# Query, key and value projections as one-pass products of high and low parts

**Trace summary.** How to read it: one execution, slowest core, us unless ns; L and a number is a source line. 1 busy time by engine, 2 the same in 40 slices (tenths; PEclk the granted TensorE clock), 3 DMA queues, 4 the chain that set the end, 5 groups by cost and what they waited for, 6 DMA issues and landing times. The chain is left out here.

```text
span 958.3 us, 15051 instructions
## 1 busy us (share of the span) xinstructions
PE 746.7 (78%) x4892; PEld 476.4 (50%) x4892; DVE 544.8 (57%) x1262; ACT 425.9 (44%) x934; POOL 400.1 (42%) x607
## 2 busy tenths in 40 slices
PE   4678889888998898888875858697783399999920
PEld 2243455445554454454542424343773388888820
DVE  4244576667766576666763613636772166666645
ACT  1111364454544454445642544534761266666610
POOL 2312343454353434444331333645777244444410
PEclk9977899999998999999997988978897599999965
DMA  7381655346452555436463008030000123323269
GB/s 246 85 159 34 122 92 96 75 95 119 72 111 73 106 90 101 83 68 117 68 120 146 3 1 261 2 123 33 26 24 25 44 84 95 94 87 97 84 221 332
DMA packets 82356, 93.78 MB, mean 98 GB/s; under 512 B 39087, under 2 KB 71000, under 8 KB 79082
## 3 DMA queue, kind: packets, MB, share of 16 engines
q1 hardware_dynamic: 69482, 76.69, 35.0%
q0 software_dynamic: 5504, 11.54, 3.4%
q10 hardware_dynamic: 7296, 4.59, 1.6%
HBM read 61.73 MB, written 30.67 MB: 96 GB/s over the span
## 5 line engine op out<-in xcount | busy, mean ns | idle before, releaser
L585 ACT ACTIVATE probs_t<-t_b 128x512 f32<-128x512 f32 (+1 forms) x384 | 179.6, 527 | 187.3 <-PE t_b L474 186.7
L659 DVE TENSOR_REDUCE nmax<-s_b 128x1 f32<-128x512 f32 (+3 forms) x512 | 212.9, 477 | 42.5 <-PE s_b L460 42.5
L1383 PE MATMUL ebank<-ew_hi,split 128*128 (+1 forms) x624 | 151.5, 306 | 12.5 <-DVE x L1557 6.4
L456 PE MATMUL s_b<-ks,qs 96*128 96x512 bf16 (+3 forms) x512 | 143.9, 310 | 6.7 <-DVE nmax L659 3.9
L474 PE MATMUL t_b<-qs,ks 99*128 99x512 bf16 (+3 forms) x512 | 132.6, 304 | 12.1 <-DMA qs<-shift_p 10.4
L419 POOL TENSOR_SCALAR_AFFINE_SELECT probs_t<-probs_t 128x384 f32<-128x384 f32 x128 | 66.7, 521 | 178.2 <-ACT probs_t L585 177.4
L498 PE MATMUL ot_b<-probs_t,vh 128*32 128x512 f32 (+3 forms) x1024 | 97.1, 531 | 39.2 <-POOL probs_t L422 22.4
L1383 PEld LDWEIGHTS ebank<-ew_hi,split 128*128 128x128 f32 (+1 forms) x624 | 108.3, 192 | 30.1 <-issue 20.1
L1360 POOL DMA_INDIRECT yr_d<-arena x72 | 69.0, 959 | 98.1 <-DVE arena L1587 96.0
L460 PE MATMUL s_b<-causal,ident_b 128*128 128x128 bf16 x512 | 101.4, 224 | 0.0
L498 PEld LDWEIGHTS ot_b<-probs_t,vh 128*32 128x32 f32 x1024 | 39.1, 127 | 100.3 <-issue 93.8
(11 more groups left out here) (190 smaller groups left out, 1267.7 us busy)
## 6 DMA issues: line engine op xcount, KB each, us to landing
stack_d<-arena SPq DMA_DIRECT2D x16, 768.0 KB, 3.8
qs<-stack_d SPq DMA_DIRECT2D x96, 128.0 KB, 4.4
arena<-yr_d SPq DMA_DIRECT2D x16, 512.0 KB, 10.5
arena<-in_w_dram SPq DMA_DIRECT2D x9, 704.0 KB, 4.4
ks<-stack_d SPq DMA_DIRECT2D x16, 384.0 KB, 7.8
arena<-disp_d SPq DMA_DIRECT2D x36, 128.0 KB, 2.6
arena<-in_x_t_dram SPq DMA_DIRECT2D x8, 512.0 KB, 9.8
ks<-stack_d SPq DMA_DIRECT2D x16, 256.0 KB, 8.6
```

The lines of the kernel that those rows point to most:

```text
L456: nc.tensor.matmul(s_b[u][:, at:at + (qt + 1) * P], qs[0:KROWS, ring(g), g % HALF, qt * P:(qt + 1) * P], ks[0:KROWS, ring(g), g % HALF, 0: ...
L585: nc.scalar.activation(probs_t[:, group % 2, g % GH, u * S:u * S + m], t_b[u][:, 0:m], ACT.Exp).then_inc(exp_done, 1)
L659: v.tensor_reduce(nmax[:, g // GH % 2, g % GH * NQ + qt:g % GH * NQ + qt + 1], s_b[u][:, at:at + (qt + 1) * P], AX_X, ALU.max, negate=True ...
L1383: last = nc.tensor.matmul(y_b(n), h(c, m), w[0:m, bass.ds(e, 1), c, :].rearrange("p a n -> p (a n)"), start=c == 0 and i == 0, stop=c == F ...
```

**Old kernel.**

- Time, median of 3 runs: 957.93 us (951.26 to 965.64)
- Profiled execution: its own time, its span: 960.13 us, 958.3 us
- Granted TensorE clock, mean (1 is 2.4 GHz): 0.892
- Busy over the span: PE, weight loads, DVE, ACT, POOL: 78%, 50%, 57%, 44%, 42%
- Busy from 120 to 504 us: PE: 336.8 of 384 us

**Reference program.**

```python
cond = x + relu(x @ w_down(cond_512)) @ w_up(cond_512)
xn = layernorm(cond) * gamma + beta
q, k, v = split(einsum('bne,fe->bnf', xn, w_qkv), 3)     # 256 features each, 16 heads of 16
attn = softmax(causal(q * 16**-0.5 @ k.T))               # 512 x 512 a head
x = x + attn @ v
x = x + ffn(cond2(x, cond_512))     # a layer with weights made from cond_512, then 8 routed experts and a shared one
```

**Modification.** Each product of the weights wqkv with the normalised rows xnt becomes three products of type fp32r: high by high, low weights by high rows, high weights by low rows. ScalarE writes the rounded high part of the rows from PSUM in an activation of its own, ahead of the one that writes xnt; GpSimd subtracts it from xnt for the low part. The same is done once for the weights, in XT0 of sample 0. The float32 weights now lie where the probabilities come later. The first query product of a sample waits for both low parts.

```diff
--- before.py
+++ after.py
@@ -180,7 +180,10 @@
     wu = sb("wu", [HID, D])
     gam = sb("gam", [P, KD])
     bet = sb("bet", [P, KD])
-    wqkv = sb("wqkv", [P, KD, 3 * D])
+    wq_hi = sb("wq_hi", [P, KD, 3 * D], F32R)
+    wq_lo = sb("wq_lo", [P, KD, 3 * D], F32R)
+    xn_hi = sb("xn_hi", [P, KD, S], F32R)
+    xn_lo = sb("xn_lo", [P, KD, S], F32R)
     at = [0]
 
     def carve(words):
@@ -209,6 +212,7 @@
     shift_p = sb("shift_p", [GH * NQ, 2, SHIFT, P], BF16)
     shift_r = sb("shift_r", [GH * NQ, 2, P])
     probs_t = sb("probs_t", [P, 2, GH, PACK])
+    wqkv = probs_t[:].rearrange("p a j n -> p (a j n)")[:, 0:KD * 3 * D].rearrange("p (k n) -> p k n", k=KD)
     ot = sb("ot", [P, S])
     rinv = sb("rinv", [P, 2, NQ, GH])
     onorm = sb("onorm", [P, 2, NQ, GH * HD])
@@ -227,6 +231,7 @@
     proj_full, proj_free = sem("proj_full"), sem("proj_free")
     hs_ready, stat_ready, var_ready, eps_added, rstd_ready, xhat_ready = (
         sem(n) for n in ("hs_ready", "stat_ready", "var_ready", "eps_added", "rstd_ready", "xhat_ready"))
+    wq_high, wq_low, xn_high, xn_low = (sem(n) for n in ("wq_high", "wq_low", "xn_high", "xn_low"))
     part1, part2, split_done = sem("part1"), sem("part2"), sem("split_done")
     stack_out = [sem(f"stack_out{i}") for i in range(2)]
     stack_in = [sem(f"stack_in{i}") for i in range(2)]
@@ -398,6 +403,19 @@
                     g.tensor_tensor(var_eps[:], mv[:, :, 1], eps[:], ALU.add).then_inc(eps_added, 1)
                     pool.wait_ge(eps_added, n + 1)
                     g.tensor_tensor(rstd[:], var_eps[:], halfpow[:], ALU.pow).then_inc(rstd_ready, 1)
+                elif name[:2] == "XT":
+
+                    kd = int(name[2])
+                    pool.wait_ge(proj_free, proj(n, name) + 1)
+                    if n == 0 and kd == 0:
+                        pool.wait_ge(wq_high, 1)
+                        g.tensor_tensor(wq_lo[:], wqkv, wq_hi[:], ALU.subtract).then_inc(wq_low, 1)
+                        pool.wait_ge(wq_low, 1)
+
+                    if n > 0:
+                        pool.wait_ge(proj_full, proj(n, name) + 1)
+                    g.tensor_tensor(xn_lo[:, kd, :], xnt[:, kd, :], xn_hi[:, kd, :], ALU.subtract
+                                    ).then_inc(xn_low, 1)
                 elif name[:2] == "QK":
 
                     u = int(name[2])
@@ -514,7 +532,8 @@
 
                 since(pe, proj_free, proj(n, name))
                 if name == "QK0":
-                    pe.wait_ge(wqkv_in, 16)
+                    pe.wait_ge(wq_low, 1)
+                    pe.wait_ge(xn_low, KD * (n + 1))
                 if name == "MD":
                     pe.wait_ge(cond_in, 16)
                     last = nc.tensor.matmul(proj_b[:, 0:2 * HID], condt[:, n:n + 1].broadcast_to([P, P]),
@@ -544,16 +563,18 @@
                 elif name[:2] == "QK":
                     half, which = divmod(int(name[2]), 2)
                     at = which * D + half * P
-                    for kd in range(KD):
-                        last = nc.tensor.matmul(proj_b[:], wqkv[:, kd, at:at + P], xnt[:, kd, :],
-                                                start=kd == 0, stop=kd == KD - 1)
+                    for i, (kd, w, xn) in enumerate((kd, w, xn) for kd in range(KD) for w, xn in (
+                            (wq_hi, xn_hi), (wq_lo, xn_hi), (wq_hi, xn_lo))):
+                        last = nc.tensor.matmul(proj_b[:], w[:, kd, at:at + P], xn[:, kd, :],
+                                                start=i == 0, stop=i == 3 * KD - 1)
                 else:
                     u = int(name[1])
                     for j in range(2):
                         t = 2 * u + j
-                        for kd in range(KD):
-                            last = nc.tensor.matmul(proj_b[:, j * D:(j + 1) * D], xnt[:, kd, t * P:(t + 1) * P],
-                                                    wqkv[:, kd, 2 * D:3 * D], start=kd == 0, stop=kd == KD - 1)
+                        for i, (kd, w, xn) in enumerate((kd, w, xn) for kd in range(KD) for w, xn in (
+                                (wq_hi, xn_hi), (wq_lo, xn_hi), (wq_hi, xn_lo))):
+                            last = nc.tensor.matmul(proj_b[:, j * D:(j + 1) * D], xn[:, kd, t * P:(t + 1) * P],
+                                                    w[:, kd, 2 * D:3 * D], start=i == 0, stop=i == 3 * KD - 1)
                 last.then_inc(proj_full, 1)
 
             for s in STEPS:
@@ -576,6 +597,8 @@
         def _(act):
             def exponentials(g):
                 group = g // GH
+                if g == 0:
+                    act.wait_ge(wq_low, 1)
 
                 if g % GH == 0:
                     since(act, pv_done, group - 1)
@@ -600,8 +623,14 @@
                 elif name[:2] == "XT":
                     kd = int(name[2])
                     act.wait_ge(consts_in, 4 * 16)
+                    since(act, xn_low, KD * n)
+                    nc.scalar.activation(xn_hi[:, kd, :], proj_b[:], ACT.Identity, scale=gam[:, kd:kd + 1],
+                                         bias=bet[:, kd:kd + 1]).then_inc(xn_high, 1)
                     nc.scalar.activation(xnt[:, kd, :], proj_b[:], ACT.Identity, scale=gam[:, kd:kd + 1],
                                          bias=bet[:, kd:kd + 1]).then_inc(proj_free, 1)
+                    if n == 0 and kd == 0:
+                        act.wait_ge(wqkv_in, 16)
+                        nc.scalar.activation(wq_hi[:], wqkv, ACT.Copy).then_inc(wq_high, 1)
                 elif name[:2] == "QK":
                     u = int(name[2])
```

**Estimate beforehand.** TensorE was taken to set the pace during attention (88% busy from 120 to 504 us). Sum: 958 - 13 (products) + 13 (waits) + 4 (clock) + 4 (start) = 966 us, range 951 to 981.

**Outcome.** Run time went up by 2.2%.

The changed kernel takes 980.0 us (median of 4 runs, 975.3 to 982.9) against 957.1 us (4 runs, 951.3 to 965.6): a ratio of 1.022, with a 95% interval of 1.017 to 1.027. The profiled execution took 975.3 us, 15 us more than that of the kernel before. A median here is over all runs of a kernel, and a ratio leaves out each run that lies more than 1.5% above the fastest of its kernel: among the experiments these are one of the changed kernel (990.5 us) and one of the kernel with the parts alone (995.3 us), and without them the two medians are 974.1 and 982.3 us.

What follows compares the result with a forecast made beforehand.

Steps and rivals of the forecast that it cites:

- The products give 2.2 us per sample, 13 us in all: Projections on TensorE: query or key tile from 1.70 to 1.34 us, value pair about the same; 13 us gained over six samples.
- The wait is 2.1 us, six times: Product with the probabilities: TensorE waits for GpSimd's subtraction, then clearing; some 2.1 us per sample, 13 us lost in six.
- The clock behind the wait costs 4 us in all: Product with the probabilities: after the new wait it may run at half the clock in some samples, adding 4 us in all.
- The start costs 4 us: Before the first query product: weights' high and low parts and x's low parts delay it from 26.7 to near 33; cost 4 us.
- One transpose only: In the step of x's second transpose: GpSimd's subtraction before clearing the last head was priced, a wait of some 2.1 us.
- The counter-case: Attention: GpSimd's new work ends before TensorE needs the cleared probabilities, so no new wait, 13 us stay gained, 949 us.

Runs made afterwards that it cites:

- the parts alone: The kernel before, float32 products kept, with only the making of the rows' two parts added, unread, weights not split: 983.1 us, ratio 1.022.
- the repeat: The changed kernel run again without any edit, on the same chip as the other experiments: 977.1 us, ratio 1.015 to the kernel before.

**Why the prediction was right or wrong.**

The main cause of the loss is a new wait on GpSimd. In samples 2 to 7 its subtraction for the second transpose of the rows stands ahead of its clearing of the future in the last head of a group, and TensorE then stands 2.44 us in front of the product of values with probabilities, six times, 14.6 us; in some of them the clock falls behind the wait. With the subtraction put behind the clearing, and nothing else changed, the kernel took 963.7 us instead of 977.1 on the same chip, where the kernel before took 957.5; without the longest of its four executions the changed kernel's median is 974.1, so the order is worth 10 to 13 of some 17 to 20 us. With the parts of the rows made and the products left in float32 it took 983.1 us, so the products are not what costs.

The forecast was 966 us, in a range of 951 to 981, with a chance of 0.15 for slower by over 2%. The time was 980.0, near the upper end, and the ratio 1.022 (1.017 to 1.027) lies about the 2%. Said right: the wait, its place and its cause; said too small: the net loss, 8 us in the sum of the forecast and 22.9 us measured. That the time still lies in the range, it owes to the width of the range. The two profiled executions differ by 15.2 us only, so the terms below, which are read from traces, can't account for all of the 22.9. Point by point:

- **The products give 2.2 us per sample, 13 us in all: wrong, the term was too large.** It took one fp32r product of 512 columns at its duration less the latency, 223 ns, and six of them at 1.34 us against 1.70. In the trace a query or key tile keeps TensorE for 1.44 to 1.59 us, where it was 1.71 to 1.92 before: the products follow each other by 227 ns, and the first of a row holds the second back by another 0.1 us. A pair of value tiles takes 1.53 us and before 1.73, so it gains 0.2 us where the forecast had 0.36. Four query or key tiles and two pairs of value tiles give 1.5 us per sample; the stretches with the products of five samples, 251.3 us before, became 243.1, which is 1.6 each. The granted clock was 0.94 in both. (With the parts alone and float32 products these stretches took 247.7 and 247.3 us, at a clock of 0.97 and 0.96, so a few microseconds of such a difference can be the clock.) Against the 2.2 us of the forecast this is some 4 us, over six samples, of the 14 by which the time was missed. The Trainium skill, TensorE: Matmul & The Clock Gate, section Back-to-back issue gap, gives N / 2.4 + 2.5 ns as the gap of an isolated product at the high clock; by it the estimate is 216 ns for 512 columns, and the trace has 227 with a weight load for each. Its N / 1.2 at the low clock, 427 ns, agrees with the trace, where they follow each other by 0.43 us in the first query tiles.
- **The wait is 2.1 us, six times: right.** It measured 2.44 us. The chain was as long as forecast: from the start of the transposes through the activations, the subtraction and the clearing to the product it took 4.38 us (317.19 to 321.57), and 4.4 were expected. What differed is TensorE, which was done with its other work 1.94 us after that start, at 319.13; the forecast had taken the 2.30 us of the kernel before (309.67 to 311.97).
- **The clock behind the wait costs 4 us in all: about right.** The row that it was read from, 4.07 us for 24 instructions, was cut off by the end of its window; the whole product of 32 took 4.50 us at the low clock and 2.36 at the high one, 2.1 us more. In the profiled execution it fell in three of the six steps, which then take 15.4 us for 13.4, about 6 us. In the repeat it did so once fully and once in half, about 3 us. The granted clock has two levels, 1.2 and 2.4 GHz, and what TensorE did before it fell was to wait 2.44 us; but the same wait also left it high. On the two levels the Trainium skill, TensorE: Matmul & The Clock Gate, section What's actually happening, says the same and names none between them; the trace agrees, with the fp32r products 0.43 us apart at the low level and 0.23 at the high one.
- **The start costs 4 us: right.** The weights' low part took 3.42 us of GpSimd and the first query product stood 6.3 us later behind the first transpose; at the first scores 4.3 us of it were left, and 4.9 in the second trace of the same kernel.
- **One transpose only: a step that was missing.** The forecast priced the subtraction of the second transpose of the rows and not that of the first, two steps earlier. With the second put behind the clearing the product still waits 0.77 us in these steps, since GpSimd works without a gap from the first subtraction on (1.27 us), through three clearings, to 0.1 us ahead of the product. The four-step stretches around these six products take 70.7 us together there and 67.0 in the kernel before. How much of this is the subtraction and how much the doubled activations, which push the exponentials back as well, was not tried apart.
- **No term for the end of the kernel: it differs in the traces.** From the conditional layer on the code is the same, yet it took 382.6 us in the profiled execution before, and 385.8 and 391.5 in the two of the changed kernel. Of these 3.2 and 8.9 us, 1.5 and 6.0 lie in one stage, where the clock stayed at its low level for longer, as the last section shows; this changes from execution to execution.

The counter-case (no new wait, 949 us) would have needed GpSimd to be done 2.4 us earlier. Even with the wait cut to 0.77 us the time was 963.7, so the gain of the products, about 9 us, doesn't turn into a faster kernel. By the terms above that kernel, with the subtraction behind the clearing, should be about level with the one before, and it measured 6 us slower (ratio 1.000 to 1.008). Its trace shows where, for one execution of each: up to the conditional layer it took 575.4 us and the kernel before 575.7, so attention is level, as the terms say; from there on it took 388.5 against 382.6, in code that is the same, and 4.5 of these 5.9 us are the clock in the stage of the last section. The kernel with float32 products, the parts made and the good order, 9.8 us above the kernel before, has such an end too: 392.1 us. What stays open is why all five traces of altered kernels have a longer end (385.8 to 392.1 us) than the one trace of the kernel before: the luck of single executions, or something of the change that reaches there.

**What to carry to other kernels.**

Before work is given to an engine with idle time, look at the place in its queue where it will stand: an engine at 42% busy gave TensorE a wait of 2.44 us, because its short work for the critical product now came behind longer work that nobody needed for two more steps. Put what the bottleneck waits for first, and what has slack behind it; here that one swap was worth 10 to 16 us, more than the whole arithmetic of the change. And price a split product by the pace of a row of them with its weight loads, not by a duration less a latency: 0.25 us of the expected 0.36 per tile were there.

**What the runs showed of the hardware.**

The releaser that the trace names can be the wrong one of several. The wait of 2.44 us is put down to ScalarE's exponentials, while the clearing on GpSimd ended 0.1 us ahead of the product and the exponentials that it needs over 3 us ahead.

The granted clock differs between executions in code that doesn't change. Eighteen activations that write the stacked weights, in the stage ahead of the experts, where TensorE has stood idle for 5 to 6 us; duration ns min/median/max, and first and last start. In the kernel before:

```profile
L1167 ACT ACTIVATE wst<-w_b x18: 464/464/464, 625.3 to 660.4; 128x352 fp32r<-128x352 f32 x18
```

in the changed kernel:

```profile
L1196 ACT ACTIVATE wst<-w_b x18: 463/463/464, 637.6 to 674.2; 128x352 fp32r<-128x352 f32 x18
```

and in the same kernel, run again:

```profile
L1196 ACT ACTIVATE wst<-w_b x18: 464/464/465, 631.0 to 672.1; 128x352 fp32r<-128x352 f32 x18
```

That is 35.1, 36.6 and 41.1 us for the same matmuls, which set the pace there. In the first, TensorE's groups of four take 2.71 us three times behind the wait, 1.67 once and 1.45 from then on:

```profile
631.68 2.71 PE L1135 MATMUL w_b<-arena,vt 128*128 128x352 f32 x4
634.32 0.66 PE L1140 MATMUL w_b<-brow,pick 41*128 41x352 f32 x1
634.91 1.67 PE L1135 MATMUL w_b<-arena,vt 128*128 128x352 f32 x4
636.50 0.42 PE L1140 MATMUL w_b<-brow,pick 41*128 41x352 f32 x1
636.86 1.45 PE L1135 MATMUL w_b<-arena,vt 128*128 128x352 f32 x4
```

Over these stretches the mean granted clock was 0.86, 0.82 and 0.72; in the third, TensorE's groups of four took 2.71 us seven times before they became faster. Two executions of one kernel so differ by 4.5 us in one stage, which is as much as some of the effects sought here.
